# One-hot tile by one VectorE comparison instead of two ScalarE steps

## The edit

ScalarE's two steps (the distance |row - partition|, and relu of one minus it) go, with their tile `dist`. One `tensor_scalar` of VectorE compares the row (bf16, in SBUF) with a column that holds the partition number, and writes `ohT` (float32r, in SBUF), in VectorE's turn between `elo` and `oh`. The transfer that refills `row` waits for `ohT` in place of `dist`.

```diff
-        minus_part = sb("minus_part", [L, 1])
+        part_col = sb("part_col", [L, 1])
...
-                        sp.wait_ge(s.dist_ok, PAIRS * (g.i - 1))
+                        sp.wait_ge(s.ohT_ok, PAIRS * (g.i - 1))
...
-                nc.gpsimd.iota(minus_part[:], pattern=[[0, 1]], base=0, channel_multiplier=-1,
+                nc.gpsimd.iota(part_col[:], pattern=[[0, 1]], base=0, channel_multiplier=1,
                                allow_small_or_imprecise_dtypes=True).then_inc(s.consts, 1)
...
-                def take_distance(u):
...
-                    nc.scalar.activation(dist[:, u.k % 2, :], row[:, g.k % 2, 2 * L * at:2 * L * (at + 1)],
-                                         ACT.Abs, bias=minus_part[:, 0:1]).then_inc(s.dist_ok, 1)
...
-                    if u.within(NU):
-
-                        act.wait_ge(s.dist_ok, u.i + 1)
-                        nc.scalar.activation(ohT[:, u.k % 2, :, :].rearrange("p t e -> p (t e)"), dist[:, u.k % 2, :],
-                                             ACT.Relu, bias=one_col[:, 0:1], scale=-1.0).then_inc(s.ohT_ok, 1)
-                    if u.back(-1).within(NU):
-                        take_distance(u.back(-1))
...
                         nc.vector.tensor_tensor(elo[:, u.k % 2, :], eT_bank[u.k % 2][:, 0:2 * L], ehi[:, u.k % 2, :].bitcast(f32),
                                                 ALU.subtract).then_inc(s.elo_ok, 1)
+                        g, at = u.group(PAIRS), u.k % PAIRS
+                        if at == 0:
+                            dve.wait_ge(row_sem[g.k % 2], 16 * g.uses(2))
+                        nc.vector.tensor_scalar(ohT[:, u.k % 2, :, :].rearrange("p t e -> p (t e)"), row[:, g.k % 2, 2 * L * at:2 * L * (at + 1)],
+                                                part_col[:, 0:1], None, ALU.is_equal).then_inc(s.ohT_ok, 1)
```

More of the change, by code:

```diff
@@ L170, in bass_gnn_preln_layer_kernel @@
         elo = sb("elo", [L, 2, 2 * L], f32r)
-        dist = sb("dist", [L, 2, 2 * L])
         ohT = sb("ohT", [L, 2, 2, L], f32r)
@@ L216, in bass_gnn_preln_layer_kernel @@
             zero_st0 zero_st1 zero_st2 zero_st3
-            Qw_ps Qhi_ok Qlo_ok eT_ps ehi_ok elo_ok dist_ok ohT_ok pre_ps pre_ok hi_ok lo_ok oh_ok sums_ps
+            Qw_ps Qhi_ok Qlo_ok eT_ps ehi_ok elo_ok ohT_ok pre_ps pre_ok hi_ok lo_ok oh_ok sums_ps
             win_in win_ok win_st
@@ L715, in windowed @@
                 def windowed():
-                    act.wait_ge(s.local_st, 32)
-                    take_distance(Step(0))
                     q_hi(Step(0))
```

## The program it belongs to

```python
h = jnp.maximum(_layernorm(x, axis=-1), 0.0)
rel_inputs = jnp.concatenate([h[src], h[dst], edge_attr], axis=-1)
rel_effects = _mlp(rel_inputs, re_w1, re_b1, re_w2, re_b2)   # relu(x @ w1 + b1) @ w2 + b2
agg_effects = jax.ops.segment_sum(rel_effects, dst, num_segments=12500)
effect_inputs = jnp.concatenate([h, agg_effects], axis=-1)
return x + _mlp(effect_inputs, ea_w1, ea_b1, ea_w2, ea_b2)
```

## The kernel as it stood

| | |
|---|---|
| median time | 2200.57 us |
| span of the profiled execution | 2198.8 us |
| PE busy | 1901.7 us (86%) |
| VectorE (DVE) busy | 1737.5 us (79%) |
| GpSimd (POOL) busy | 1613.0 us (73%) |
| ScalarE (ACT) busy | 1534.3 us (70%) |
| of it the two steps for `ohT` | 388.2 + 388.9 us, 784 each |
| gathers waited for VectorE | 25.0 us, 82 times |

### Profiler output for the unedited kernel

How to read it: one execution, slowest core, us unless ns; L and a number is a source line. 1 busy time by engine, 2 the same in 40 slices (tenths; PEclk the granted TensorE clock), 3 DMA queues, 4 the chain that set the end, 5 groups by cost and what they waited for, 6 DMA issues and landing times.

```text
span 2198.8 us, 59224 instructions
## 1 busy us (share of the span) xinstructions
PE 1901.7 (86%) x14932; PEld 1834.9 (83%) x14932; DVE 1737.5 (79%) x3872; ACT 1534.3 (70%) x3792; POOL 1613.0 (73%) x1608
## 2 busy tenths in 40 slices
PE   4768788898998989889889898998889888989997
PEld 3667788798988888889889888988888888888986
DVE  6967777787878888878878788887888778878884
ACT  4656666676777777767767677776777777767774
POOL 3367777777777777777777777777777777777773
PEclk9989999999999999999999999999999999999998
DMA  8777676677776777677777677776677777777773
GB/s 244 261 231 222 203 203 204 205 207 215 206 215 201 206 226 216 195 212 223 208 195 219 206 215 212 213 218 207 208 212 212 211 210 214 213 210 218 209 216 97
DMA packets 257429, 462.80 MB, mean 210 GB/s; under 512 B 72656, under 2 KB 172536, under 8 KB 257384
## 3 DMA queue, kind: packets, MB, share of 16 engines
q1 hardware_dynamic: 181688, 256.34, 37.2%
q0 software_dynamic: 75264, 205.62, 33.9%
q10 hardware_dynamic: 432, 0.33, 0.1%
HBM read 397.39 MB, written 50.83 MB: 204 GB/s over the span
## 4 chain that ended last, share of the span: by engine, by line
PE 35%; SPq 24%; DMA 14%; issue 12%; POOL 8%; DVE 6%; DVEq 0%; ACT 0%; POOLq 0%; ACTq 0%
SPq L384 15%; POOL area L569 8%; DMA sums_dram<-win_out 5%; PE bank L1130 4%; PE bank L1099 4%; PE bank L1102 4%; PE bank L1100 4%; PE bank L1131 4%; PE bank L1103 4%; PE bank L1101 4%; PE bank L1081 4%; DMA S_in<-sums_dram 3%; DMA e_in<-in_edge_attr 3%; DVE hlo L911 1%; DMA area<-P_dram,idx 1%
## 5 line engine op out<-in xcount | busy, mean ns | idle before, releaser
L569 POOL DMA_INDIRECT area<-P_dram,idx x1568 | 1574.1, 1004 | 486.4 <-issue 452.4
L897 DVE TENSOR_TENSOR area<-bank,area 128x512 f32<-128x512 f32 x784 | 540.7, 690 | 330.6 <-issue 187.1
L703 ACT ACTIVATE hhi<-area 128x512 fp32r<-128x512 f32 x784 | 498.3, 636 | 402.0 <-DVE area L897 311.1
L1130 PE MATMUL bank<-hhi,oh 128*128 128x258 f32 x1568 | 482.9, 329 | 119.7 <-DVE hlo L911 119.3
L911 DVE SCALAR_TENSOR_TENSOR hlo<-area,hhi 128x512 fp32r<-128x512 f32 x784 | 537.2, 685 | 0.0
L1099 PE MATMUL bank<-whi,ehi 128*128 128x256 f32 x1568 | 516.3, 329 | 0.0
L1102 PE MATMUL bank<-Qhi,ohT 128*128 128x256 f32 x1568 | 448.4, 286 | 0.0
L1100 PE MATMUL bank<-wlo,ehi 128*128 128x256 f32 x1568 | 448.0, 286 | 0.0
L1101 PE MATMUL bank<-whi,elo 128*128 128x256 f32 x1568 | 445.2, 284 | 0.0
L1103 PE MATMUL bank<-Qlo,ohT 128*128 128x256 f32 x1568 | 442.5, 282 | 0.0
L1130 PEld LDWEIGHTS bank<-hhi,oh 128*128 128x128 f32 x1568 | 304.7, 194 | 139.0 <-DVE hlo L911 123.0
(11 more groups left out here) (73 smaller groups left out, 2164.9 us busy)
## 6 DMA issues: line engine op xcount, KB each, us to landing
e_in<-in_edge_attr SPq DMA_DIRECT2D x112, 896.0 KB
row<-local_row_dram SPq DMA_DIRECT2D x112, 448.0 KB, 4.8
area<-P_dram,idx POOLq DMA_INDIRECT x1568
sums_dram<-zeros SPq DMA_DIRECT2D x116, 129.0 KB
win<-sums_dram SPq DMA_DIRECT2D x112, 129.0 KB
sums_dram<-win_out SPq DMA_DIRECT2D x112, 129.0 KB
P_dram<-area SPq DMA_DIRECT2D x25, 512.0 KB, 3.4
S_in<-sums_dram SPq DMA_DIRECT2D x98, 129.0 KB
```

What stands on the lines that cost most here:

```text
L569: nc.gpsimd.indirect_dma_start(out=P_in[:, b, t, :], out_offset=None, in_=P_dram[:, :], in_offset=bass.IndirectOffsetOnAxis(ap=idx[:, g.k ...
L703: nc.scalar.activation(hhi[:, v.k % 2, :, 0:HID], pre[:, v.k % 2, :, :], ACT.Relu).then_inc(s.hi_ok, 1)
L897: nc.vector.tensor_tensor(pre[:, b, :, :], pre_bank[b][:, :].rearrange("p (t c) -> p t c", t=2), P_in[:, g.k % 2, 2 * at:2 * at + 2, :], A ...
L1130: nc.tensor.matmul(o, oh[:, b, t, :], hhi[:, b, t, :], start=(at == 0 and t == 0), stop=False)
```

## On the chip

Run time went up by 1.1%.

The changed kernel takes 2225.16 us (median of three runs, 2219.82 to 2231.55) against 2200.57 us before: a ratio of 1.011, 95% interval 1.0079 to 1.0142. It is about 25 us slower. The profiled execution has a span of 2223.4 us, 24.6 us more than before.

What follows compares the result with a forecast made beforehand. The prediction took GpSimd's gathers to bound the kernel (2060 of 2199 us) and added some 35 us, a third of the 120 us for gathers held throughout, with nothing for ScalarE's relief: 2235 us, range 2190 to 2315.

Steps and rivals of the forecast that it cites:

- GpSimd sets the pace, and ScalarE's relief is worth nothing: GpSimd's gathers and the waits before them take 2060 of 2199 us; relieving ScalarE of two steps per pair gains about nothing.
- The step fits into VectorE's idle time: VectorE idles 0.59 us a pair, and a comparison of 256 elements costs 0.42 us, so the added time fits.
- The step runs in a fast form, about 0.2 us, and blocks gathers although it reads one tile: VectorE's new step was expected to run like an early TENSOR_SCALAR, 0.64 ns an element, and to hold up GpSimd's gathers.
- A gather already under way may be held, and about a third of the 120 us that this would cost was taken: If a gather's whole 1.0 us can be held: 784 x 0.2 x 0.77, 120 us; some 35 us were taken.
- If only the start is held, the price is 12 us: If only a gather's start can be held: 0.2 of every 1.31 us, 0.1 us each, 784 times, 12 us.
- The prediction's strongest case against itself: Gathers are held at their start alone, or the new step's slow form blocks nothing; the time stays at 2205 us.

## Afterwards

### Why the prediction was right on the direction and near on the size

The main cause of the loss: GpSimd's gathers set the pace of this kernel, and a gather that is issued while VectorE's new step runs can be held until that step, and mostly also the comparison for the other one-hot tile (`oh`) right behind it, is done. The gathers' busy time rose from 1574.1 to 1598.0 us with their idle time unchanged, 23.9 of the 25 us lost. With the same comparison reading its second operand from PSUM, VectorE was busier still and the kernel took 2206.17 us; with both operands in SBUF 2233.17 us.

- *GpSimd sets the pace, and ScalarE's relief is worth nothing.* Right. From the first gather to the last no gap between two gathers is longer than 0.32 us, before or after. With the step left out altogether ScalarE was busy 959.5 us in place of 1534.3, and the time was 1.0011 of the one before (0.999 to 1.0032).
- *The step fits into VectorE's idle time.* Nearly right. With the partition number in PSUM, VectorE was busy 89% of the span, 217 us more than before, and the time was 1.0028 of the one before (1.0006 to 1.005), which is some 6 us. The gathers were 5.8 us longer there, though not under the new step: those that started while VectorE made `hlo` (the remainder of the relu, a step that reads two tiles from SBUF) were held for 91.8 us, against 68.8 before, and those under `oh` for 2.0, against 23.0.
- *The step runs in a fast form, about 0.2 us, and blocks gathers although it reads one tile.* That it blocks them was right: 289 gathers started under it and were held for 36.1 us, where 257 under the comparison with the number in PSUM were held for 0.8 us. The fast form is not shown. The step takes 344 ns, 1.34 ns an element, and the next one starts 0.26 us after it; the plain comparison takes 408 ns. The 0.64 ns an element that were expected came from a step of 1,792 elements, and time that does not grow with the elements weighs less there: VectorE's steps of 512 elements take 0.68 us and those of 256 elements 0.41, which leaves some 0.14 us of it, an estimate. Whether the form of the step holds the gathers or the column of partition numbers, which is read from SBUF too, these runs do not tell apart.
- *A gather already under way may be held, and about a third of the 120 us that this would cost was taken.* This step failed. (A third is 40 us; 35 were added.) Of the gathers that were free at their start, 203 had a whole new step inside them, and none took over 0.96 us. VectorE hardly waited for such gathers either: some 420 new steps began more than 0.06 us into a gather and had time to end in it, and 99% of them took 347 ns at most, with a median of 342. By the Trainium skill, "SBUF — State Buffer", section "SBUF: two separate sides", GpSimd is locked out of writing descriptors while VectorE runs a step in a mode that uses two ports. Whether the new step runs in such a mode, no run here shows; behind a gather's start, the 203 gathers show no lock.
- *If only the start is held, the price is 12 us.* This was what happened, and the term was too small by half: the gathers grew by 23.9 us. The sum took about 120 held gathers (15% of 784) for 0.1 us each. The number came out, 119 that were held by more than 0.015 us. What failed is the 0.1 us each: it was 0.30 us. Of the 119, 41 waited for the new step alone, 3.3 us in all, and 78 did not get in between it and the comparison right behind, which reads two tiles from SBUF, and waited for that one too, 32.3 us in all. The sum had no term for that second step. Against it, `oh` itself caught fewer, 5.7 us in place of 23.0. The three sums, 36.1 less 17.3 and 1.9 more at `hlo`, give 20.7 of the 23.9 us; the rest lies among the other gathers and in the rounding of rows. That the number of 120 came out is partly luck, since starts are not spread evenly: 170 more gathers started with the step or shortly behind it and were not held. Why they gather there was not tried.

So 2235 us came from two errors that partly cancelled: a part of a gather that is never held, and a start that is held three times as long. The prediction's strongest case against itself, gathers held at their start alone, had that mechanism right and put it at 2205 us, 20 us too low (by its own term of 12 us it would be 2212). The time is near for a reason that was half wrong, and that is luck.

### What to carry to other kernels

Where GpSimd's indirect transfers set the pace, as here, a VectorE step is priced less by its length than by the chance that a gather is issued under it, and by what step comes right behind: compare the gathers' mean duration and their least (1004 and 942 ns before) and look which steps run where one is long. Two steps in a row that hold gathers were the dear case, 32.3 of 36.1 us; whether a step with an operand in PSUM between them would win that back was not tried. Moving work off an engine that gates nothing bought nothing, and the engine that receives it needs free time and also operands that do not hold up the pacing engine. One operand in PSUM was enough here to make a longer step cheaper than a short one.

### What the runs showed that was not expected

The hold is at the very start of a gather, as sharp as the timeline can show: under a step with one operand from SBUF and one from PSUM the mean time over 0.945 us is 0.003 us (257 gathers), under the same step with both from SBUF it is 0.245 us (266 gathers). What comes first goes first: gathers that started before the new step, or within 0.04 us behind its start, were not held, and 31 times the step ran up to 0.07 us later instead. A gather that is held can miss the gap between two such steps in a row: 1.54 us where 0.95 is usual. And the kernel before already spent 92 of its 2200 us in this way, at `hlo` and `oh`, which the profile shows as busy time of GpSimd and not as a wait. That the time would fall by as much without them is an estimate, as no run took them away.
